# Graph layer on one core: the dense branch in pairs of row tiles between the steps of the edge groups

## The chip, the cores and the metric

One core of one Trainium2 chip. The time is the device time of one execution, in microseconds (us); several executions are given by their median. Engines by the names of the profile: PE is TensorE (PEld its weight loads), DVE is VectorE, ACT is ScalarE, POOL is GpSimd, SP is SyncE with its DMA queue. All arithmetic of the parts treated here is in 32-bit floats.

## The reference

3125 nodes with 256 features, 53125 edges sorted by target node `src` (the row that is summed into).

```python
xn = layernorm(x)
agg = segment_sum(edge_weight[:, None] * xn[dst], src, 3125)      # sparse branch
x1 = x + agg @ gnn_W.T + gnn_b + mix(xn)                          # mix: dense branch
# mix: q, k, v = xn @ Wq, Wk, Wv (8 heads); Q, K = elu(q) + 1, elu(k) + 1
#      KV = sum over all nodes of K (x) v;  msg = (Q KV) / (Q . sum K + eps)
#      m = layernorm(msg @ Wm) * g1 + b1;  h = relu(concat(xn, m) @ W1) @ W2
#      result xn + layernorm(h) * g2 + b2
n3 = layernorm(x1)
# 16 experts, hidden 512, the best 2 of softmax(n3 @ gate_w + gate_b) per node
out = x1 + sum over the 2 chosen of gate * ((silu(n3 @ w1[e]) * (n3 @ w2[e])) @ w3[e])
```

## The kernel before

The nodes lie in 25 row tiles of 128 (NT). The running sum `agg` of all tiles stays on chip. The program has these stages, each engine with its own written-out queue:

1. Start: norm of x, keys, KV, and `y = xn @ gnn_W.T`, stored in DRAM as `y_rows`.
2. **Thirteen edge groups** (NG = 13, `add_up(g)`), each of 32 edge tiles of 128 edges that were sorted on chip. POOL gathers the 32 tiles of `y_rows` of the next group while this one runs (L582). A group has 56 steps: 32 row steps, in which DVE writes a weighted one-hot matrix (`hot_row`, L1064), PE multiplies it with the gathered tile (L733) and DVE adds the result to the tile's own bin of `agg` (`evict_row`, L1076); then 24 cross steps for edges that fall in another bin (`hot_cross` L1069, PE L748), where DVE adds the results of two steps at once (`evict_pair`, L1082). DVE makes the hot matrix of step t + 4 (LEAD = 4) ahead of the eviction of step t. The eviction of t waits for the product of step t | 1. PE can thus be at most four steps ahead, and four PSUM banks take the products.
3. Between these steps groups 0 to 10 sort the edges of group g + 2: on DVE `count_bins` after step 2, `find_places` after step 16, `make_records` in four chunks (L982, L988), and `make_list` after the last step; on ACT `slot_hot` for each chunk (L392, L394); on PE `prefix` after step 12 and `reorder` of the chunks after steps 28, 34, 42 and 50 (L658). Groups 11 and 12 have no sorting.
4. **The dense stage**: five turns of five tiles (U = 5): `query`, `attend`, `turn_msg`, `merge`, `turn_n1`, `hidden` (L799), `hidden_down` (L807) on PE, the norms and products on DVE (L1181 to L1211) and ACT. The third norm and the expert gate (L628, L820) of turn i - 1 run inside turn i.
5. Routing on DVE, then 64 expert tiles (bound by weights from DRAM and PE), the way back and the output.

The waits are semaphores that each engine raises after its instruction; every engine goes strictly through its queue in order. Instructions that `beside`-like conditions place "after step t" stand in the queue behind that step's matmul (PE) or eviction (DVE).

Of the kernel before, what the change touches and what calls it, by code (L numbers as in the profile page):

```python
# [22 lines left out]
def gps_layer(nc, x, src, dst, edge_weight, gnn_W, gnn_b, Wq, Wk, Wv, Wm, W1, W2, g1, b1, g2, b2,  # L23
# [35 lines left out]
    assert NT == U * TURNS and GE * NG == COLS and 0 < LAST_ROW <= COLS and ETILES % WS == 0  # L59
# [6 lines left out]
    with ExitStack() as ctx:  # L66
# [46 lines left out]
        stat = sb("stat", [P, 3, U, 10])  # L113
# [39 lines left out]
        tok = ring(C, U, 0)  # L153
        feat = ring(C)
        neg = ring(C)
        wide = ring(2 * C)
        n3 = ring(C)
        n3T = ring(C, 2)
# [58 lines left out]
        ring_q, ring_qneg, ring_qexp, ring_qelu = sem("ring_q"), sem("ring_qneg"), sem("ring_qexp"), sem("ring_qelu")  # L217
        ring_att, ring_msg, ring_msgT, ring_msgT_sb = sem("ring_att"), sem("ring_msg"), sem("ring_msgT"), sem("ring_msgT_sb")
        ring_mm, ring_n1, ring_n1T, ring_n1T_sb = sem("ring_mm"), sem("ring_n1"), sem("ring_n1T"), sem("ring_n1T_sb")
        ring_h, ring_h_sb, ring_h2, ring_h2_read = sem("ring_h"), sem("ring_h_sb"), sem("ring_h2"), sem("ring_h2_read")  # L220
        ring_x1 = sem("ring_x1")
        ring_n3, n3_stored, ring_n3T, ring_n3T_sb, ring_gate, logits_made = sem("ring_n3"), sem("n3_stored"), sem("ring_n3T"), sem("ring_n3T_sb"), sem("ring_gate"), sem("logits_made")
        ring_var = [sem(f"ring_var{n}") for n in range(3)]
        ring_std = [sem(f"ring_std{n}") for n in range(3)]
# [10 lines left out]
        def ready(t):  # L235
            return t + 1 + U

        def free(t):
            return t + 1

        def tile_of(a, i, j):
            return a[:].rearrange("p (a b) c -> p a b c", b=U)[:, bass.ds(i, 1), j, :].rearrange("p a c -> p (a c)")

        def xnT_of(k, i, j):
            return xnT[:, k, :].rearrange("p (a b c) -> p a b c", b=U, c=P)[:, bass.ds(i, 1), j, :].rearrange("p a c -> p (a c)")
# [22 lines left out]
        def _(sp):  # L268
            sp.sem_inc(n3_stored, 16)
# [42 lines left out]
            def store_n3(i):  # L312
                sp.wait_ge(ring_n3, ready(i * U + U - 1))
                if i < TURNS - 1:
                    sp.dma_start(n3_tiles[:, i * U:(i + 1) * U, :], n3[:, :, :]).then_inc(n3_stored, 16)
                else:
                    sp.dma_start(n3_tiles[:, i * U:NT - 1, :], n3[:, 0:U - 1, :]).then_inc(n3_stored, 16)
                    sp.dma_start(n3_rows[(NT - 1) * P:N, :], n3[0:LAST, U - 1, :]).then_inc(n3_stored, 16)

            n3_tiles = n3_rows[0:(NT - 1) * P, :].rearrange("(t p) c -> p t c", p=P)  # L320
            for i in range(TURNS):
                store_n3(i)
# [14 lines left out]
            sp.wait_ge(n3_stored, 16 + 16 * TURNS + 16)  # L337
# [37 lines left out]
        def _(act):  # L375

            for s in (ring_qexp, ring_msgT_sb, ring_n1T_sb, ring_h_sb, ring_n3T_sb, *ring_std):
                act.sem_inc(s, U)
            act.sem_inc(e_silu, 2)
            act.wait_ge(consts_ready, 1)  # L380
            def x_roots(i):
                own = slice(i * U, (i + 1) * U)
                act.wait_ge(var_ready, i + 1)
                act.activation(x_root[:, 0, own], x_stat[:, own, 7], ACT.Sqrt, bias=epsc[:, 0:1]).then_inc(std_ready, 1)
# [56 lines left out]
            act.wait_ge(evicted, NG * EVICTS)  # L441

            def q_exp(i, j):
                act.wait_ge(ring_qneg, ready(i * U + j))
                act.nop(nofuse=True)
                act.activation(neg[:, j, :], neg[:, j, :], ACT.Exp).then_inc(ring_qexp, 1)

            def copy_out(i, j, produced, b, to, done):
                act.wait_ge(produced, ready(i * U + j))
                act.nop(nofuse=True)  # L450
                act.activation(to, bank[b][:, 0:C], ACT.Copy).then_inc(done, 1)

            def n3_turned(i, j):
                copy_out(i, j, ring_n3T, 5 + j % 2, n3T[:, j % 2, :], ring_n3T_sb)

            def std(n, i, j):
                act.wait_ge(ring_var[n], ready(i * U + j))
                act.nop(nofuse=True)
                act.activation(stat[:, n, j, 8:9], stat[:, n, j, 7:8], ACT.Sqrt, bias=epsc[:, 0:1]).then_inc(ring_std[n], 1)

            def n1_turned(i, j):
                act.wait_ge(ring_n1T, ready(i * U + j))
                act.nop(nofuse=True)
                for k in range(KC):
                    last = act.activation(feat[:, j, k * P:(k + 1) * P], bank[j][:, k * P:(k + 1) * P], ACT.Identity,
                                          scale=g1c[:, k:k + 1], bias=b1c[:, k:k + 1])
                last.then_inc(ring_n1T_sb, 1)

            def hidden(i, j):
                act.wait_ge(ring_h, ready(i * U + j))  # L470
                act.nop(nofuse=True)
# [975 lines left out]
```

## Time and profile before

| | us |
|---|---|
| median of 3 runs | 1556.02 (1554.13 to 1560.62) |
| the profiled execution | 1556.67 |
| its span | 1554.9 |
| PE busy | 1216.0 |
| DVE busy | 959.5 |
| POOL busy | 578.6 |
| ACT busy | 357.8 |
| edge groups, first hot matrix of group 0 to last eviction | 174.97 to 864.89 |
| dense stage, to the end of the addition that makes the logits | 864.90 to 1105.91 |

Rows of the timeline give the start in us, the busy time in us, engine, line, operation, tiles, count, and in square brackets the idle time before and what ended it. A 32-bit matmul leaves two records, so that x10 at L748 is five steps.
### The profile page before, as it was taken

The numbers are of one execution on the slowest core, as the hardware profiler recorded it, in microseconds if no ns is written. First come the engines' busy times: TensorE is split into PE (matmuls) and PEld (weight loads), VectorE is DVE, ScalarE is ACT, GpSimd is POOL, SyncE is SP. The second block draws the span as 40 slices with busy tenths as digits, with TensorE's granted clock in tenths as the row PEclk, the third lists the DMA queues.
The fourth block names the chain that finished last, engine by engine and source line by source line (L and its number), as shares of the span: only waits on it lengthen the run. The fifth ranks groups of instructions, "written<-read, shape, count | busy, mean of one in ns | idle before, by whom it ended". The sixth has DMA issues, their size and how long they took to land.

```text
span 1554.9 us, 24067 instructions
## 1 busy us (share of the span) xinstructions
PE 1216.0 (78%) x7172; PEld 1016.4 (65%) x7172; DVE 959.5 (62%) x2681; ACT 357.8 (23%) x881; POOL 578.6 (37%) x587
## 2 busy tenths in 40 slices
PE   0589786776777677677789999999339999999990
PEld 0466565664555555455554788998229999999990
DVE  2962378898889888888989565544752222222225
ACT  0445231232033123213300333334111111111110
POOL 1420477666547545644743000000033333333320
PEclk9789877998999999899999999999559999999995
DMA  3211233222223222222321000000058999999967
GB/s 115 69 35 34 70 104 99 89 89 82 71 69 103 68 66 88 85 65 69 104 68 47 1 2 17 17 17 17 15 179 285 332 333 329 335 332 335 338 219 254
DMA packets 118264, 196.07 MB, mean 126 GB/s; under 512 B 13420, under 2 KB 67498, under 8 KB 118186
## 3 DMA queue, kind: packets, MB, share of 16 engines
q1 hardware_dynamic: 92074, 123.82, 23.7%
q0 software_dynamic: 26112, 71.34, 14.4%
q8 instruction: 33, 0.54, 0.1%
q14 instruction: 45, 0.37, 0.1%
HBM read 177.12 MB, written 17.99 MB: 125 GB/s over the span
## 4 chain that ended last, share of the span: by engine, by line
PE 59%; DVE 21%; issue 6%; DVEq 6%; DMA 3%; POOL 2%; SPq 2%; ACT 1%; ACTq 0%; POOLq 0%
PE psum L891 15%; PE psum L733 8%; PE psum L901 7%; PE psum L748 6%; PE psum L799 6%; PE psum L658 5%; DVE agg L1076 4%; PE psum L807 3%; DVE agg L1082 2%; PE psum L679 2%; DVE record L988 2%; POOL arena L582 2%; DVE in_tile L982 2%; DVE hot L1064 1%; DVEq L1091 1%
## 5 line engine op out<-in xcount | busy, mean ns | idle before, releaser
L582 POOL DMA_INDIRECT arena<-y_rows,gather_i x416 | 406.5, 977 | 334.0 <-DVEq L1011 129.6
L733 PE MATMUL psum<-arena,hot 128*128 128x256 f32 x832 | 270.2, 468 | 137.5 <-DVE hot L1064 79.0
L733 PEld LDWEIGHTS psum<-arena,hot 128*128 128x128 f32 x832 | 172.7, 228 | 224.3 <-DVE hot L1064 121.8
L392 ACT ACTIVATE in_slot<-iota,place_f 128x128 f32<-128x128 f32 x416 | 127.0, 387 | 452.4 <-DVE place_f L977 397.7
L748 PE MATMUL psum<-arena,hot 128*128 x624 | 161.7, 394 | 38.4 <-DVE hot L1069 34.9
L1076 DVE TENSOR_TENSOR agg<-psum,agg 128x256 f32 x416 | 175.8, 423 | 19.7 <-PE psum L733 18.2
L891 PEld LDWEIGHTS psum<-arena 128*128 128x128 f32 x1536 | 181.0, 194 | 4.9 <-issue 2.5
L891 PE MATMUL psum<-arena 128*128 128x128 f32 x1536 | 181.5, 277 | 2.0 <-DVE arena L1373 2.0
L1380 DVE TENSOR_TENSOR arena<-psum,arena 128x512 f32<-128x512 f32 x64 | 44.2, 691 | 202.8 <-PE psum L891 202.8
L748 PEld LDWEIGHTS psum<-arena,hot 128*128 128x128 f32 x624 | 108.9, 190 | 80.4 <-issue 70.4
L1064 DVE TENSOR_SCALAR hot<-iota,node_in_bin,weight 128x128 f32<-128x128 f32 x416 | 145.4, 355 | 24.3 <-issue 24.0
L605 POOL DMA_INDIRECT chosen_rows<-arena,back_at x64 | 63.3, 989 | 219.5 <-DVE arena L1387 214.7
L595 POOL TENSOR_TENSOR xnT<-xnT,token 128x1600 bf16<-128x1600 bf16 x2 | 10.5, 5272 | 302.3 <-DVE xnT L1349 302.3
L658 PE MATMUL psum<-record,in_slot 128*128 128x96 f32 x832 | 108.9, 288 | 13.4 <-DVE record L988 13.4
L1082 DVE TENSOR_TENSOR agg<-psum,agg 128x512 f32<-128x512 f32 x156 | 106.5, 683 | 20.8 <-PE psum L748 20.5
L658 PEld LDWEIGHTS psum<-record,in_slot 128*128 128x128 f32 x832 | 106.5, 203 | 16.1 <-DVE record L988 13.8
L524 ACT ACTIVATE arena<-psum 128x512 f32<-128x512 f32 x64 | 38.2, 597 | 335.0 <-PE psum L891 335.0
L1069 DVE TENSOR_SCALAR hot<-iota_all,node,weight 128x128 f32<-128x128 f32 x312 | 97.7, 350 | 8.2 <-issue 8.1
L901 PE MATMUL psum<-arena 128*128 128x256 f32 x384 | 90.8, 379 | 0.0
L901 PEld LDWEIGHTS psum<-arena 128*128 128x128 f32 x384 | 69.2, 190 | 7.4
L600 POOL DMA_INDIRECT xnT<-n_rows,token_of x64 | 62.1, 971 | 28.7 <-issue 18.9
L988 DVE TENSOR_TENSOR record<-in_tile,edge 128x256 f32<-128x256 f32 x156 | 64.6, 469 | 3.9
(199 smaller groups left out, 1612.5 us busy)
## 6 DMA issues: line engine op xcount, KB each, us to landing
arena<-in_L_ffn_w_dram SPq DMA_DIRECT2D x144, 512.0 KB, 5.8
xnT<-in_L_ffn_w_dram SPq DMA_DIRECT2D x48, 512.0 KB
arena<-y_rows,gather_i POOLq DMA_INDIRECT x416, 2.7
arena<-chosen_rows SPq DMA_DIRECT2D x8, 640.0 KB, 8.8
agg<-in_x_dram SPq DMA_DIRECT2D x4, 640.0 KB, 11.1
y_rows<-arena SPq DMA_DIRECT2D x4, 640.0 KB, 3.5
n_rows<-arena SPq DMA_DIRECT2D x4, 640.0 KB
out_dram<-agg SPq DMA_DIRECT2D x4, 640.0 KB
```

What stands on the lines that cost most here:

```text
L392: act.activation(in_slot[k % 2][:, c, :], iota[:, :], ACT.Abs, bias=place_f[:, k * CH + c:k * CH + c + 1])
L582: pool.indirect_dma_start(rows[h][:, t, :], None, y_rows, bass.IndirectOffsetOnAxis(ap=gather_i[h][:, t:t + 1], axis=0)).then_inc(gathered ...
L658: last = pe.matmul(in_order, in_slot[k % 2][:, c, :], record[k % 2][:, c, :, :].rearrange("p f t -> p (f t)"), start=(k == 0 and c == 0), ...
L733: pe.matmul(bank_of(g, t // 2)[:, (t % 2) * C:(t % 2 + 1) * C], hot[:, n % HOTS, :], rows[h][:, t, :], start=True, stop=True).then_inc(met, 1)
L748: pe.matmul(bank_of(g, unit)[:, (b % 2) * C:(b % 2 + 1) * C], hot[:, n % HOTS, :], rows[h][:, bass.ds(row_of[b], 1), :].rearrange("p t c - ...
L891: last = pe.matmul(bank[b][:, m * P:(m + 1) * P], w[s][:, k * EH + m * P:k * EH + (m + 1) * P], e_xT[:, h, k * P:(k + 1) * P], start=(k == ...
L901: last = pe.matmul(bank[6 + h][:, 0:C], e_hid[:, h, k * P:(k + 1) * P], e_w3[s][:, k * C:(k + 1) * C], start=(k == 0), stop=(k == EHC - 1))
L988: last = dve.tensor_tensor(record[k % 2][:, :, f, :], in_tile[:, :, :], edges_of(edge[:, f, :], g, k).unsqueeze(2).to_broadcast([P, CH, GT ...
L1064: dve.tensor_scalar(hot[:, n % HOTS, :], iota[:, :], node_in_bin[g % 2][:, t:t + 1], weight[g % 2][:, t:t + 1], ALU.is_equal, ALU.mult).th ...
L1069: dve.tensor_scalar(hot[:, n % HOTS, :], iota_all[:, (b + 1) * P:(b + 2) * P], node[g % 2][:, bass.ds(col, 1)], weight[g % 2][:, bass.ds(c ...
L1076: dve.tensor_tensor(own, bank_of(g, t // 2)[:, (t % 2) * C:(t % 2 + 1) * C], own, ALU.add).then_inc(evicted, 1)
L1082: dve.tensor_tensor(own, bank_of(g, GT // 2 + a), own, ALU.add).then_inc(evicted, 1)
```

## The change

The dense branch, up to the residual into `agg`, leaves its stage and goes in pairs of tiles (12 pairs and one single) into the 13 groups: pair g between the steps of group g, at places written out in `beside` on PE and on DVE and in one loop on ACT. It uses PSUM banks 4 to 6, and matmuls are 256 wide where the two tiles share a weight. The elu takes its negative part by two ACT instructions. KV is finished after step 6 of group 0. The sort's PE parts move from steps 28, 34, 42, 50 to 28, 36, 46, 54 and its DVE records from 22, 26, 35, 43 to 22, 27, 35, 45. The third norm and the gate become a stage of their own behind the last group, tile by tile. Lines of the old dense stage are all removed.

```diff
+        q_neg, q_elu = wky[:, 0, :], wky[:, 1, :]
+        tok = wv[:, :, :]
+        feat = sb("feat", [P, KC, 2 * P])
+        relu_h = sb("relu_h", [P, HC, 2 * P])
...
# ACT
-            for g in range(2, NG):
-                for k in range(CHUNKS):
-                    slot_hot(g, k)
+            for g in range(NG):
+                sorts = g + 2 < NG
+                query_exp(g)              # Relu(-q), drain, Exp(-that): both tiles
                 act.preload_act_table(ACT.Sqrt)
+                message_turned(g)         # bank 4 -> feat
+                std(0, g)
+                if sorts: slot_hot(g + 2, 0)
+                n1_turned(g)              # bank 4 -> feat, two instructions
+                if sorts: slot_hot(g + 2, 1)
+                hidden_relu(g, 0)
+                hidden_relu(g, 1)
+                if sorts: slot_hot(g + 2, 2)
+                std(1, g)
+                if sorts: slot_hot(g + 2, 3)
+                if g + 1 < NG:
+                    act.preload_act_table(ACT.Exp)
...
# PE: beside(g, step) stands behind the matmul of each step
+            def query(i):
+                w = len(pair_of(i)) * P
+                if i >= 1:
+                    pe.wait_ge(d_down_read, 2 * i)
+                for m in range(KC):
+                    for k in range(KC):
+                        last = pe.matmul(bank[4][:, m * w:(m + 1) * w], wq[:, k, m * P:(m + 1) * P], xnT[:, k, 2 * i * P:2 * i * P + w],
+                                         start=(k == 0), stop=(k == KC - 1))
+                last.then_inc(d_q, 1)
...
+            def hidden(i, m):             # 4 matmuls of 256 columns for each m
+                for k in range(2 * KC):
...
+            def down(i, j):
+                if j == 0:
+                    pe.wait_ge(d_relu, 2 * i + 2)
...
+            def beside(g, step):
+                sorts = g + 2 < NG
+                if step == 0: query(g)
+                if step == 9: attend(g)
+                if step == 12 and sorts: prefix(g + 2)
+                if step == 17: turn_tok(g, d_msg, d_msgT)
+                if step == 20: merge(g)
+                if step == 28 and sorts: reorder(g + 2, 0)
+                if step == 30: turn_tok(g, d_n1, d_n1T)
+                if step == 33: hidden(g, 0)
+                if step == 34: hidden(g, 1)
+                if step == 36 and sorts: reorder(g + 2, 1)
+                if step == 38: hidden(g, 2)
+                if step == 40: hidden(g, 3)
+                if step == 44: down(g, 0)
+                if step == 46 and sorts: reorder(g + 2, 2)
+                if step == 48 and len(pair_of(g)) == 2: down(g, 1)
+                if step == 54 and sorts: reorder(g + 2, 3)
...
# PE behind the groups
+            for t in range(NT + 2):
+                if t < NT: turn_n3(t)     # waits n3_ready; bank t % 4
+                if t >= 2: gate(t - 2)    # bank 7
...
# DVE: beside(g, step) stands behind the eviction of each step
+            def beside(g, step):
+                sorts = g + 2 < NG
+                if step == 2 and sorts: count_bins(g + 2)
+                if step == 4: query_elu(g)            # one 128x512 instruction
+                if step == 6 and g == 0: keys_and_values()
+                if step == 11: message(g)
+                if step == 16 and sorts: find_places(g + 2)
+                if step == 21: pair_stats(0, g, d_merged, 5)
+                if step == 22 and sorts: make_records(g + 2, 0)
+                if step == 25: first_norm(g)
+                if step == 27 and sorts: make_records(g + 2, 1)
+                if step == 35 and sorts: make_records(g + 2, 2)
+                if step == 45 and sorts: make_records(g + 2, 3)
+                if step == 51: pair_stats(1, g, d_down, 4)
+                if step == 55: residual(g)
...
# DVE behind the groups
+            for i in range(TURNS + 1):
+                if i < TURNS:
+                    x_stats(TURNS + i)
+                if i >= 1:
+                    x_root_of(TURNS + i - 1)
+                    for t in range((i - 1) * U, i * U):
+                        dve.tensor_scalar(n3[:, t, :], agg[:, t, :], x_stat[:, t, 6:7], x_root[:, 1, t:t + 1],
+                                          ALU.subtract, ALU.mult).then_inc(n3_ready, 1)
+            dve.wait_ge(gated, NT)
+            dve.tensor_tensor(logits[:, :, :], bank[7][:, 0:NT * NE].rearrange("p (t e) -> p t e", e=NE),
+                              gate_row[:, :].unsqueeze(1).to_broadcast([P, NT, NE]), ALU.add)
```

(The one-line conditions above stand in two lines each in the kernel.)

## Rows read from the trace of the kernel before

**Rows 1.** Windows by stage: length, busy us by engine, then PEclk, DMA share, GB/s.
```profile
175.00:248.00 73.00, 50.37 (x194) 38.29 (x194) 51.83 (x154) 13.91 (x36) 55.63 (x58) 0.75 0.34 104
...
247.87:792.80 544.93, 398.87 (x1860) 304.98 (x1860) 482.63 (x1370) 139.07 (x360) 319.33 (x326) 0.91 0.26 79
792.80:829.26 36.46, 32.94 (x112) 17.66 (x112) 33.89 (x100) 0.00 (x0) 27.59 (x29) 1.00 0.35 105
829.26:864.90 35.64, 31.58 (x106) 16.29 (x104) 33.00 (x96) 0.00 (x0) 1.90 (x2) 1.00 0.04 12
864.90:1105.91 241.01, 226.92 (x1650) 209.15 (x1650) 125.16 (x480) 94.83 (x236) 0.00 (x0) 0.98 0.04 14
```

**Rows 2.** Timeline of DVE, group 4 and the start of group 5.
```profile
410.94 0.34 DVE L1064 TENSOR_SCALAR hot<-iota,node_in_bin,weight 128x128 f32<-128x128 f32 x1 [1.26 <-issue]
...
433.19 0.34 DVE L1064 TENSOR_SCALAR hot<-iota,node_in_bin,weight 128x128 f32<-128x128 f32 x1
...
435.55 0.34 DVE L1064 TENSOR_SCALAR hot<-iota,node_in_bin,weight 128x128 f32<-128x128 f32 x1
...
437.41 0.43 DVE L1064 TENSOR_SCALAR hot<-iota,node_in_bin,weight 128x128 f32<-128x128 f32 x1
...
459.50 0.69 DVE L1082 TENSOR_TENSOR agg<-psum,agg 128x512 f32<-128x512 f32 x1 [0.62 <-PE psum L748]
...
461.73 0.68 DVE L1082 TENSOR_TENSOR agg<-psum,agg 128x512 f32<-128x512 f32 x1
...
465.31 0.35 DVE L1064 TENSOR_SCALAR hot<-iota,node_in_bin,weight 128x128 f32<-128x128 f32 x1 [1.26 <-issue]
```

**Rows 3.** Timeline of PE, the end of group 4: a reorder and steps behind it.
```profile
457.08 1.92 PE L658 MATMUL psum<-record,in_slot 128*128 128x96 f32 x16
458.84 2.35 PE L748 MATMUL psum<-arena,hot 128*128 x10
461.02 1.89 PE L733 MATMUL psum<-arena,hot 128*128 128x256 f32 x8
```

**Rows 4.** The chain that ended last, in the dense stage: start, us, records.
```profile
891.74 7.15 PE psum L799 x64
898.88 8.65 PE psum L807 x40
```

**Rows 5.** Groups of instructions by line and form, 864 to 1106.
```profile
L1181 DVE BATCH_NORM_STATS2 stat<-psum 128x6 f32<-128x256 f32 x50 | 21.4, 428 | 34.8 <-PE psum L807 34.0 <-issue 0.8
L1199 DVE TENSOR_SCALAR arena<-psum,stat 128x256 f32<-128x256 f32 x25 | 12.9, 518 | 0.4
L1156 DVE SCALAR_TENSOR_TENSOR arena<-psum,tiny 128x128 f32<-128x128 f32 x50 | 12.2, 286 | 1.9
```

**Rows 6.** Timeline of ACT in group 4: the one-hot work of one sort chunk.
```profile
433.72 2.43 ACT L392 ACTIVATE in_slot<-iota,place_f 128x128 f32<-128x128 f32 x8
436.22 1.06 ACT L394 ACTIVATE in_slot<-in_slot 128x1024 f32<-128x1024 f32 x1
```

**Rows 7.** Timeline of PE after idle time, in groups 4 and 0.
```profile
430.45 4.34 PE L733 MATMUL psum<-arena,hot 128*128 128x256 f32 x12 [4.19 <-DVE hot L1064]
```
```profile
216.43 3.73 PE L658 MATMUL psum<-record,in_slot 128*128 128x96 f32 x16
219.95 2.43 PE L733 MATMUL psum<-arena,hot 128*128 128x256 f32 x6
```

**Rows 8.** Timeline of DVE in the start: statistics and norm of five tiles.
```profile
61.34 1.72 DVE L935 BATCH_NORM_STATS2 x_stat<-agg 128x6 f32<-128x256 f32 x5
...
65.52 3.15 DVE L982 TENSOR_TENSOR in_tile<-place_i,iota 128x256 f32<-128x256 int32 x1
```

**Rows 9.** Timeline of PE, the gates of two tiles at the dense stage's end.
```profile
1101.37 0.87 PE L820 MATMUL psum<-gw,arena 128*128 128x16 f32 x4
...
1102.55 0.87 PE L820 MATMUL psum<-gw,arena 128*128 128x16 f32 x4
```

**Rows 10.** Windows of the same stretch.
```profile
1100.00:1102.00 2.00, 2.00 (x12) 1.93 (x11) 1.52 (x7) 0.89 (x4) 0.00 (x0) 0.50 0.00 0
1102.00:1104.00 2.00, 2.00 (x12) 2.00 (x12) 0.57 (x2) 0.63 (x3) 0.00 (x0) 0.50 0.03 9
```

More of the change, by code:

```diff
@@ L448, in copy_out @@
[L448 to L471, printed above, removed]
-                act.activation(wide[:, j, :], bank[j][:, :], ACT.Relu).then_inc(ring_h_sb, 1)
@@ L498, in _, with query_exp @@
[L498 to L505 removed]
+            def query_exp(i):
+                act.wait_ge(d_q, i + 1)
+                w = KC * len(pair_of(i)) * P
+                act.activation(q_neg[:, 0:w], bank[4][:, 0:w], ACT.Relu, scale=-1.0)
+                act.drain()
+                act.activation(q_neg[:, 0:w], q_neg[:, 0:w], ACT.Exp, scale=-1.0).then_inc(d_exp, 1)
@@ L508, in _ @@
+            act.preload_act_table(ACT.Exp)
             act.wait_ge(logits_neg, 1)
@@ new lines, in attend @@
+            def attend(i):
+                w = len(pair_of(i)) * P
+                pe.wait_ge(d_elu, i + 1)
+                if i == 0:
+                    pe.wait_ge(kvd_ready, 1)
+                for j in range(len(pair_of(i))):
+                    for m in range(KC):
+                        last = pe.matmul(bank[5 + j][:, m * (P + HPC):(m + 1) * (P + HPC)], q_elu[:, m * w + j * P:m * w + (j + 1) * P],
+                                         KVd[:, m, :], start=True, stop=True)
+                last.then_inc(d_att, 1)
@@ new lines, in down @@
+            def down(i, j):
+                if j == 0:
+                    pe.wait_ge(d_relu, 2 * i + 2)
+                for k in range(HC):
+                    last = pe.matmul(bank[4][:, j * C:(j + 1) * C], relu_h[:, k, j * P:(j + 1) * P], w2[:, k, :],
+                                     start=(k == 0), stop=(k == HC - 1))
+                if j == len(pair_of(i)) - 1:
+                    last.then_inc(d_down, 1)
+            def beside(g, step):
+                sorts = g + 2 < NG
+                if step == 0:
+                    query(g)
+                if step == 9:
+                    attend(g)
+                if step == 12 and sorts:
+                    prefix(g + 2)
+                if step == 17:
+                    turn_tok(g, d_msg, d_msgT)
+                if step == 20:
+                    merge(g)
+                if step == 28 and sorts:
+                    reorder(g + 2, 0)
+                if step == 30:
+                    turn_tok(g, d_n1, d_n1T)
+                if step == 33:
+                    hidden(g, 0)
+                if step == 34:
+                    hidden(g, 1)
+                if step == 36 and sorts:
+                    reorder(g + 2, 1)
+                if step == 38:
+                    hidden(g, 2)
+                if step == 40:
+                    hidden(g, 3)
+                if step == 44:
+                    down(g, 0)
+                if step == 46 and sorts:
+                    reorder(g + 2, 2)
+                if step == 48 and len(pair_of(g)) == 2:
+                    down(g, 1)
+                if step == 54 and sorts:
+                    reorder(g + 2, 3)
```

494 lines of the change are left out of this document (197 added, 297 removed).

## The prediction

> **What bounds the kernel now.** I read the windows by stage first, then the timelines of DVE, PE and ACT through one group, then the chain of waits in the dense stage. The ten groups 1 to 10 take 544.9 us, 54.5 us each, with DVE busy 482.6 and PE 398.9 [rows 1]. DVE sets their pace: a row step costs it 0.62 us (435.55 to 437.41 are three steps) [rows 2], a step on PE 0.44 us (2.18 us for the five behind the reorder) [rows 3]. PE is limited by the hot matrices, which come only four steps ahead. Where PE has a block of its own of 1.76 us, the reorder, that lead does not cover it quite: DVE then waits 0.62 us [rows 2, 3]. So a block is free up to some 1.15 us and is paid above it, unless DVE has a block of its own at the same place. Groups 11 and 12, with no sort, take 36.5 and 35.6 us. The dense stage takes 241.0 us, PE busy 226.9 of it [rows 1]: there PE is the bound. From the logits on nothing is changed.
>
> **What is removed.** The whole stage, 241.0 us.
>
> **What is added on PE per pair.** Rows give 7.15 us for 32 matmuls of 128 columns, 0.22 each, and 8.65 us for 20 of 256 columns, 0.44 each (0.436 from start to start) [rows 4]. Per pair: query 4 x 0.44 = 1.75; attend 4 x about 0.23 = 0.9; two times four transposes 0.9; merge 1.75; hidden 16 x 0.44 = 7.0; down 8 x 0.44 = 3.5. Sum 15.8 us, the same work as before, since width halves the count and doubles each.
>
> **What is added on DVE per pair.** Hot and eviction last 0.34 and 0.42 us and cost 0.62 together [rows 2], so an instruction costs its duration less some 0.07. Elu, 128x512, as an eviction of that size: 0.6. Message: four of 0.286 [rows 5], two small ones, a reciprocal and drains: 1.35. Statistics, two of 0.43 [rows 5] and two aggregates: 1.05, twice. First norm, two of 0.52 [rows 5] and a reciprocal: 1.1. Residual, four of the norm's kind, reading PSUM or two operands, a reciprocal, three drains: 2.0. Sum 7.2 us; from 6.5 to 8.
>
> **The walk through a sorted group.** G is its first hot matrix.
>
> *Row steps.* Before, step 21 is over at G + 22.25 (433.19 against 410.94) [rows 2]. Elu, message and the first statistics make that G + 25.3; call it T. Query stands behind PE's step 0, while DVE is still in residual and list of the group before. Attend is 0.9 and within the lead. Merge stands behind step 20, which PE reaches while DVE is in `find_places`, where PE idles 4.19 us today [rows 7]. These three I take as hidden, with 0.3 us for attend where PE's clock is low. If that cover is gone, merge costs 0.6 and attend at half clock 0.7.
> Then DVE: step 22 and the first records 2.36 [rows 2], three steps, first norm 1.1, two steps, second records 1.74 (2.36 less a step): step 28 begins at T + 8.3, and the hot of step 33 is out at T + 9.7. PE has step 33 done at T + 10.1.
>
> *Cross steps.* Here PE gets four hidden blocks (7.0), two reorders (3.5) and two downs (3.5) between steps 33 and 51, beside 18 steps of 0.436 (7.85): 21.8 us. DVE needs 1.11 for two of these steps (459.50 to 461.73 are four) [rows 2], so 18 x 0.555 and two records of 1.7, 13.4 us. DVE's work no longer sets the pace; PE's does, and there is nothing to hide its blocks behind. Step 51 is done at T + 32.0.
> Now the new chain of waits. DVE evicts (0.2 + 0.6), takes the second statistics (1.15), ACT the root (0.4), and only behind it in ACT's queue stands `slot_hot` of the fourth chunk, 3.56 us [rows 6]: T + 37.9. PE has done steps 52 to 54 at T + 33.3 and waits 4.6 us with the last reorder; behind it stand step 55 and all of the next group. After 4.19 us of idle time PE's clock is low: six steps take 4.34 us at 430.45, the rate of L733 being 0.44 elsewhere [rows 3, 7], and a reorder at the low clock takes 3.52 us (216.43 to 219.95) where it takes 1.76 at the high one [rows 3, 7]. I take 3.3 for it, the ends being 1.76 and 3.52: T + 41.2; step 55 T + 41.6; its eviction starts at T + 41.8. From the start of a last eviction to the next group's first hot are 3.58 us (461.73 to 465.31) [rows 2], and the residual adds 2.0: T + 47.4. The group lasts 25.3 + 47.4 + 0.3 = 73.0 us, against 54.5: 18.5 more. Ten of them: 185.
>
> **The other groups.** Group 0 has the same chain, but DVE is idle some 21 of its 73 us [rows 1], mostly for gathers, and elu, message and KV fall in there: 5 us less, 13.5. Group 11 has no `slot_hot` and no reorder: 4.1 on DVE in the row steps, 0.5 for merge, now without cover; from step 33 PE needs 18 x 0.436 + 10.5 = 18.3 us where DVE needs 10.5 and had to wait for nothing; then statistics and two pairs of steps, residual 2.0 and 1.0 for register loads that the drain no longer lets run ahead: 51.9 against 36.5, 15.5 more. Group 12 has one tile: 42.5 against 35.6 with its residual, 6.9 more.
>
> **The stage that stays.** Five tiles' statistics and norm take DVE 4.18 us (61.34 to 65.52) [rows 8]; all 25 tiles some 21. The first normed tile comes some 5.0 us after the residual: two blocks of statistics of 2.2, which the queue has ahead of it, a reciprocal and one norm. A tile costs PE 1.18 us (1101.37 to 1102.55) [rows 9] with the clock at 0.50, though PE was busy 2.00 of 2.00 us there [rows 10]. PE will have idled some 7 us before, so I take that price: 5.0 + 25 x 1.18 + 0.3 and 0.6 for the logits = 35.3 us. If the clock came back at once PE would need about 0.65 per tile and DVE would bound it: 24. The Trainium skill, "TensorE: Matmul & The Clock Gate", section "What's actually happening", says that sustained activity of PE releases the throttle. By that rule the stage gets the high clock after its first tiles. The window at 1102 doesn't bear that out for this mix of transposes and 16-column matmuls: 0.50 with PE busy throughout [rows 10].
>
> **The sum.** 13.5 + 185 + 15.5 + 6.9 + 35.3 = 256.2 added, 241.0 removed: 15.2 us more. The profiled execution took 1556.7 (span 1554.9), 0.6 above the median of 1556.0; so 1571.9 there, and 1571 as a median. SP's stores of the third norm are the same five and wait for nothing new; the expert weights start behind the routing as now.
>
> The change breaks even where a sorted group lasts (241.0 - 71.2) / 10 = 17.0 us more, 71.5 us. My 73.0 is near that, so the sign is far from sure.
>
> **Rivals.**
> *A, as walked:* 1571, with its own range 1558 to 1588 (1.5 us per group either way). Chance 0.50.
> *B, more waits in the row steps:* attend and query at low clock, merge not covered, the first norm late for step 30. For it: windows of 0.50 follow each pause now; against it: most blocks stand where DVE is busy. 2.5 us per group, 1596. Chance 0.15.
> *C, the high clock in the last stage only:* 11 us less, 1560. For it the rule on sustained activity, against it [rows 10]. The Trainium skill's page named above is its source. Chance 0.11.
> *D, the high clock there and at the last reorder:* 15 more off, 1545. Against it is that each 4.19 us pause is followed by slow steps. Chance 0.12.
> *E, the other side: PE's blocks hide.* If the four steps of lead and the pauses of PE (146 us in groups 1 to 10 [rows 1]) took in the blocks of the cross steps, only DVE's 7.2 us would stay per group, 61.7; that is 113 us less, 1458, and some 8 less in group 11: 1450. It is decided at 71.5 us per group: a third of the way, 3.5 us less (the root not holding up `slot_hot`), gives 1536. For it stands that PE's sum, 39.9 + 15.8 = 55.7 us, is below 73; against it the 0.62 us that even one 1.76 us block costs. Chance 0.12, nearly all near 1536.
>
> About 0.5% is what a measurement of this kernel can tell from no change: 1548 to 1564. Slower: most of A (0.46) and B, 0.61. Within: the rest of A, C and a little of D: 0.16. Faster: D and E, 0.23. The range leaves out B's upper part and E's: 1539 to 1596.
>
> **What would show it.** A sorted group of 73 us, G to G. PE nearly without gaps from step 33 to 51, DVE waiting there for the products of the cross steps and not the other way round. A gap of 4 to 5 us on PE ahead of the fourth reorder, ended by ACT's `slot_hot`, and a reorder of over 3 us behind it. PEclk 0.50 through the stage of norm and gate, 35 us long. It is wrong if the PE blocks find cover, if ACT reaches the fourth `slot_hot` earlier, if the clock stays high, or if row steps stretch.

## The result and the profile after

The kernel after takes 1602.04 us in the median (1595.97 to 1605.82, 9 runs), the kernel before 1554.84 (1552.62 to 1560.62, 10 runs on the same chips): ratio 1.0292, 95% interval 1.027 to 1.0314. It is slower, as forecast, but by three times as much: the profiled execution took 1601.4 us (span 1599.6), 44.7 us of span more where the sum gave 15.2, and it lies outside the range of 1539 to 1596.

The windows by stage (columns as in [rows 1], which they answer to; the first is part of group 0, from 187 on; its first hot matrix is at 175.26; then groups 1 to 10, 11, 12 with its residual, and norm and gate):
```profile
187.00:264.52 77.52, 60.02 (x260) 48.09 (x260) 54.84 (x167) 20.00 (x47) 52.62 (x54) 0.85 0.30 91
264.52:1019.63 755.11, 593.44 (x2660) 474.19 (x2660) 549.98 (x1611) 207.55 (x471) 313.66 (x320) 0.88 0.19 56
1019.63:1072.47 52.84, 44.22 (x192) 34.09 (x192) 40.91 (x124) 6.29 (x12) 29.40 (x31) 0.97 0.27 80
1072.47:1116.26 43.79, 36.21 (x158) 25.78 (x156) 36.91 (x110) 3.79 (x8) 0.00 (x0) 0.96 0.00 1
1116.26:1151.62 35.36, 29.73 (x150) 29.57 (x150) 20.06 (x81) 12.06 (x31) 0.00 (x0) 0.50 0.27 91
```
Groups 1 to 10 last 75.5 us each, where the walk gave 73.0 and before they took 54.5 [rows 1]. DVE is busy 55.0 us of each, 6.7 more than before. PE is busy 59.3: it took over the dense stage's work, and some of it at the low clock. Neither engine fills the 75.5; a chain through both and ACT does.

The timeline of PE at the end of group 4:
```profile
546.85 1.89 PE L741 MATMUL psum<-w,relu_h 128*128 128x256 f32 x8
548.58 2.75 PE L803 MATMUL psum<-arena,hot 128*128 x12
555.94 3.21 PE L624 MATMUL psum<-record,in_slot 128*128 128x96 f32 x16 [4.61 <-ACT in_slot L377]
558.94 1.09 PE L803 MATMUL psum<-arena,hot 128*128 x2
559.85 0.62 PE L791 MATMUL psum<-arena,hot 128*128 128x256 f32 x2
```
The timeline of ACT at the same place:
```profile
552.04 0.30 ACT L433 ACTIVATE stat<-stat,epsc 128x2 f32<-128x2 f32 x1 [8.05 <-DVE stat L1104]
552.24 2.43 ACT L375 ACTIVATE in_slot<-iota,place_f 128x128 f32<-128x128 f32 x8
554.74 1.06 ACT L377 ACTIVATE in_slot<-in_slot 128x1024 f32<-128x1024 f32 x1
```
And the timeline of DVE:
```profile
550.93 0.75 DVE L1101 BATCH_NORM_STATS2 stat<-psum 128x6 f32<-128x256 f32 x2
551.75 0.25 DVE L1104 BATCH_NORM_AGGREGATE stat<-stat 128x2 f32<-128x6 f32 x2
...
560.07 0.69 DVE L1061 TENSOR_TENSOR agg<-psum,agg 128x512 f32<-128x512 f32 x1 [6.47 <-PE psum L803]
560.68 0.16 DVE L1110 RECIPROCAL stat<-stat 128x2 f32<-128x2 f32 x1
```
This is to be read as one chain: `down`, statistics on DVE, the root on ACT (8.05 us of ACT's time spent waiting for it), only then `slot_hot`, though nothing in it needs the root; PE idle 4.61 us; the reorder at 3.21 us in place of the 1.76 of [rows 3]; and last DVE, which waited 6.47 us for step 55. The whole program has 50.9 us of PE waiting behind `slot_hot`, in 11 waits, and 167.6 us of DVE waiting behind PE's cross steps, this last one among them (line, what it waited for, us in all, times, longest):
```profile
DVE agg L1061 <- PE psum L803: 167.6, 75, 7.0
...
PE psum L624 <- ACT in_slot L377: 50.9, 11, 4.9
```

### The profile page after: what moved, and what is told of

It is laid out like the page before. It is cut to its first block, busy times and chain, and to the rows that moved or that the text cites. A ratio compares the mean times of both kernels' runs of the same rounds, so it can differ in the third digit from the quotient of the medians.

```text
span 1599.6 us, 22065 instructions
## 1 busy us (share of the span) xinstructions
PE 1246.1 (78%) x6692; PEld 1047.2 (65%) x6692; DVE 940.2 (59%) x2584; ACT 362.1 (23%) x818; POOL 579.1 (36%) x587
## 3 DMA queue, kind: packets, MB, share of 16 engines
q1 hardware_dynamic: 92074, 123.82, 22.9%
## 4 chain that ended last, share of the span: by engine, by line
PE 58%; DVE 21%; DVEq 6%; issue 6%; ACT 3%; DMA 3%; SPq 2%; ACTq 0%; POOL 0%; POOLq 0%
PE psum L868 14%; PE psum L803 7%; PE psum L624 7%; PE psum L878 7%; PE psum L791 6%; PE psum L732 6%; DVE agg L1055 5%; PE psum L741 3%; PE psum L645 2%; DVE hot L1043 2%; ACT in_slot L375 2%; DVE record L967 2%; DVEq L1166 1%; DVE place_i L951 1%; PE psum L706 1%
## 5 line engine op out<-in xcount | busy, mean ns | idle before, releaser
L791 PE MATMUL psum<-arena,hot 128*128 128x256 f32 x832 | 276.7, 460 | 119.3 <-DVE hot L1043 82.9
L1061 DVE TENSOR_TENSOR agg<-psum,agg 128x512 f32<-128x512 f32 x156 | 107.2, 687 | 167.7 <-PE psum L803 167.6
L1055 DVE TENSOR_TENSOR agg<-psum,agg 128x256 f32 x416 | 175.5, 422 | 25.7 <-PE psum L791 24.3
L624 PE MATMUL psum<-record,in_slot 128*128 128x96 f32 x832 | 136.3, 333 | 64.4 <-ACT in_slot L377 50.9
L624 PEld LDWEIGHTS psum<-record,in_slot 128*128 128x128 f32 x832 | 129.1, 243 | 73.4 <-issue 58.2
L803 PE MATMUL psum<-arena,hot 128*128 x624 | 163.8, 394 | 10.1 <-DVE hot L1048 10.1
L1043 DVE TENSOR_SCALAR hot<-iota,node_in_bin,weight 128x128 f32<-128x128 f32 x416 | 147.0, 359 | 26.1 <-issue 26.0
L1048 DVE TENSOR_SCALAR hot<-iota_all,node,weight 128x128 f32<-128x128 f32 x312 | 96.2, 345 | 11.2 <-issue 11.1
L1348 DVE COPY arena<-psum 128x256 f32<-128x256 f32 x64 | 27.2, 424 | 60.7 <-PE psum L878 60.7
```

What stands on the lines that cost most here:

```text
L624: last = pe.matmul(in_order, in_slot[k % 2][:, c, :], record[k % 2][:, c, :, :].rearrange("p f t -> p (f t)"), start=(k == 0 and c == 0), ...
L791: pe.matmul(bank_of(g, t // 2)[:, (t % 2) * C:(t % 2 + 1) * C], hot[:, n % HOTS, :], rows[h][:, t, :], start=True, stop=True).then_inc(met, 1)
L803: pe.matmul(bank_of(g, unit)[:, (b % 2) * C:(b % 2 + 1) * C], hot[:, n % HOTS, :], rows[h][:, bass.ds(row_of[b], 1), :].rearrange("p t c - ...
L1043: dve.tensor_scalar(hot[:, n % HOTS, :], iota[:, :], node_in_bin[g % 2][:, t:t + 1], weight[g % 2][:, t:t + 1], ALU.is_equal, ALU.mult).th ...
L1048: dve.tensor_scalar(hot[:, n % HOTS, :], iota_all[:, (b + 1) * P:(b + 2) * P], node[g % 2][:, bass.ds(col, 1)], weight[g % 2][:, bass.ds(c ...
L1055: dve.tensor_tensor(own, bank_of(g, t // 2)[:, (t % 2) * C:(t % 2 + 1) * C], own, ALU.add).then_inc(evicted, 1)
```

## The experiments

All are variants of the kernel after. The start of a sorted group is its first hot matrix; "per group" is the distance from that of group 1 to that of group 11, divided by 10, in the one profiled execution of each. Three kernels with the same code in the groups (root_last, held_tail, wide_between) gave 68.7, 68.7 and 68.5, so 0.3 us per group are not a difference. Whole times scatter more: four executions of root_last lie between 1518.01 and 1527.24. Where one time alone is given, there was one execution.

**root_last: ACT's order.**
```diff
                     slot_hot(g + 2, 2)
+                    slot_hot(g + 2, 3)
                 std(1, g)
-                if sorts:
-                    slot_hot(g + 2, 3)
```

> One edit of the changed kernel: ACT makes the one-hot work of the fourth sort chunk ahead of the second root instead of behind it. Theory (the group's tail is a chain: second statistics, root, fourth slot_hot, last reorder, last eviction, and the reorder runs at the low clock after 4.6 us of idle PE): the gap of 4.6 us and the 1.3 to 1.8 us of slow reorder go, a sorted group falls from 75.5 to about 69.2 us, 11 of them give 69 us, 1533 us in all, below the kernel before. Rival (the PE bound of the cross steps alone sets the group, and the wait is only where slack shows up): the wait moves to another place and the group stays within 1 us of 75.5, 1600 us. Rival (the root becomes late for the residual instead): DVE waits for the root by some 3 us per group, 1565 us.

Measured: 1525.43 us (1518.01 to 1527.24), ratio to before 0.9787, interval 0.9752 to 0.9822; 68.7 us per group. The timeline of PE shows the last reorder without a gap ahead of it and at the high clock:
```profile
522.27 2.75 PE L802 MATMUL psum<-arena,hot 128*128 x12
524.86 1.92 PE L623 MATMUL psum<-record,in_slot 128*128 128x96 f32 x16
526.62 0.62 PE L802 MATMUL psum<-arena,hot 128*128 x2
```
Behind it DVE goes on without a wait: eviction, residual, list. One line moved in ACT's queue is worth 6.8 us per group (4.8 up to the start of the last reorder, 2.0 from there to the last eviction), and with it the change is 2.1% faster than the kernel before. It lands below the 71.5 us at which the change breaks even.

**lean_pe: less of PE's work.**
```diff
-                for k in range(2 * KC):
-                    ... start=(k == 0), stop=(k == 2 * KC - 1)
+                last = pe.matmul(..., w1[:, KC, m * P:(m + 1) * P], feat[:, 0, 0:w], start=True, stop=True)
```
The same is done in `down`.

> Leaves work out: of the 4 matmuls of each hidden block and of each down block only one is made, 7.85 us of PE per pair. Theory (PE sets the pace in the cross steps, DVE waits): the stretch from step 33 to step 51 falls from 21.9 to about 14 us, a group by 7.8, the sum by 95 us to about 1507. Rival (DVE's added 7.2 us are what a group pays): no change beyond 10 us in the sum.

Measured: 1523.24 us, 69.6 us per group, 5.9 less for 7.8 us of work taken out. Three quarters of PE's blocks come back. The rest is another wait: with less work on PE, the third reorder of groups 1 to 10, and in five of them the second too, now stand waiting for ACT's `slot_hot`, as the fourth does. Here in group 4:
```profile
505.88 2.00 PE L624 MATMUL psum<-record,in_slot 128*128 128x96 f32 x16 [0.83 <-ACT in_slot L377]
...
514.73 2.00 PE L624 MATMUL psum<-record,in_slot 128*128 128x96 f32 x16 [1.21 <-ACT in_slot L377]
```
In groups 1 to 10 these new waits come to 1.7 us per group, of the 1.9 that are missing. The last eviction of group 4 waits 6.47 us, as in the kernel after: the late root is a cause by itself.

**warm_tail: PE kept at work ahead of the last stage.**
```diff
+            for _ in range(8):
+                pe.matmul(bank[6][:, :], w2[:, 0, 0:P], w1[:, 0, :], start=True, stop=True)
             for t in range(NT + 2):
                 if t < NT:
                     turn_n3(t)
```

> Eight matmuls of 512 columns without use, 7 us at the high clock, stand on PE ahead of the first transpose of the last stage, in its 8 us of idle time. If only idle time lowers the clock, it stays at 1.00 through that stage, a tile costs 0.65 on PE, DVE bounds it, and the stage falls from 35.4 to about 25 us (1591). If the mix of transposes and 16-column matmuls does not hold the clock, it falls back to 0.50 within a few us, and the stage falls by 2 to 4 us only. If the clock is raised by this for nothing because the stage has another bound, it stays at 35.4.

Measured: 1601.19 us, within the range of the kernel after. By the traces the logits begin at 1149.80 and not at 1151.05, a stage 1.4 us shorter, below the 2 to 4 of the second case. Windows of its last stage (columns as in [rows 1]):
```profile
1122.00:1126.00 4.00, 2.75 (x26) 2.50 (x25) 3.85 (x18) 2.08 (x7) 0.00 (x0) 1.00 0.49 164
1126.00:1130.00 4.00, 4.00 (x26) 4.00 (x25) 3.85 (x18) 1.65 (x5) 0.00 (x0) 0.58 0.49 164
1130.00:1138.00 8.00, 8.00 (x43) 8.00 (x42) 6.21 (x25) 2.90 (x9) 0.00 (x0) 0.50 0.49 164
```
The first tiles go at the high clock (one takes 0.64 us, 1125.46 to 1126.10), then the clock falls to 0.50. Ahead of the fall PE was not busy throughout: it waited 1.09 us ahead of 1121.44 and 1.25 us ahead of 1125.46 and had 2.75 of 4.00 us of work in 1122 to 1126. The clock falls 1.3 us behind the second wait (near 1126.7, where a transpose goes from 0.42 to 0.67 us). So this run doesn't tell whether the mix or the pauses brought the clock down. What it shows is that the clock stays low from there, with PE busy 8.00 of 8.00 us. The Trainium skill, "TensorE: Matmul & The Clock Gate", section "What's actually happening", ties the high clock to sustained activity. For bringing the clock up, this mix of transposes and 16-column matmuls doesn't agree: 0.50 here from 1130, in the kernel after, and in [rows 10], all with PE busy throughout.

**early_rec: the row steps' work earlier.** `query_elu` and, in group 0, `keys_and_values` at step 1, `attend` at step 6, the second records at step 26.
```diff
-                if step == 9:
+                if step == 6:
                     attend(g)
...
-                if step == 4:
+                if step == 1:
                     query_elu(g)
...
-                if step == 27 and sorts:
+                if step == 26 and sorts:
                     make_records(g + 2, 1)
```

> Two placements: the elu goes from step 4 to step 1 on DVE and attend from step 9 to step 6 on PE, into the pause that count_bins makes (KV of group 0 goes to step 1), and the second records go from step 27 back to step 26, so that the register loads ahead of step 28 have a step to run beside. Theory (the 2.5 us by which a sorted group is longer than forecast are attend at the low clock, about 1.1, the exposed loads, about 0.8, and the rest the slow last reorder): a group falls by 1.5 to 2 us, the sum by 17 to 22. Rival (these waits only use up slack that the fourth reorder's chain swallows): no change of a group, since that chain starts from step 51 and moves with it; this would be seen as the same length with a longer gap elsewhere.

Measured: 1590.36 us, 74.9 us per group, 0.6 less where 1.5 to 2 were expected. `attend` goes ahead of the pause at `count_bins`, and in all ten groups it takes 1.06 us, the high clock's time; in the kernel after it takes 1.12 to 1.97. The stretch from the group's start to T (the first hot matrix behind the first statistics) gets 0.8 us shorter. But the first reorder is slow (3.73 us) in eight of the ten groups, where it is in five of the kernel after, and this takes 0.25 us back. In group 4 it stays fast, and there the first hidden block starts 35.9 us behind the group's start (521.95 against 486.07), in the kernel after 37.4 (528.02 against 490.67):
```profile
488.83 1.06 PE L706 MATMUL psum<-KVd,wky 128*128 128x132 f32 x8
...
549.88 3.70 PE L624 MATMUL psum<-record,in_slot 128*128 128x96 f32 x16 [4.61 <-ACT in_slot L377]
```

**root_early: both orders.** The edits of root_last and early_rec.

> The fourth slot_hot ahead of the second root, and with it elu at step 1, attend at step 6, keys and values at step 1, the second records at step 26. Theory (the two edits act at different places, so their effects add): 1525 less the 11 us that the early places gave by themselves, 1515 us, 68.0 us per sorted group. Rival (the early places only moved a wait that the late reorder then set again): with the late wait gone they are worth more, up to 1.5 us per group, 1508. Rival (in a group bound by PE's sum they are worth nothing): 1522 to 1526.

Measured: 1519.89 us (1519.11 to 1520.35), ratio 0.9771 (0.9755 to 0.9787), 68.2 us per group. Per group the early places give 0.6 us again, in both cases about twice what kernels of one code differ by; the sum over the whole (5.5 us between medians) isn't clear of the scatter of root_last, whose range covers that of root_early. What they seemed to give in group 0 does not come again: it ends at 264.52 in the kernel after, 260.93 in early_rec, 255.68 in root_last and 255.86 here. `attend` takes 1.06 us in all ten groups, and the first reorder 3.73 us in all ten.

**root_lean: less of PE's work, without the late wait.** The edits of root_last and lean_pe.

> The fourth slot_hot ahead of the second root, and PE's hidden and down products with one matmul of four only (the output isn't the reference's): this takes 7.8 us of PE's work and the late wait out of a group. Theory (from step 33 to 51 PE's work sets the pace, then the chain of ACT): each alone gave 6.8 and 5.9 us per group; both together give their sum as long as DVE does not take over. DVE has 61.7 us of its own per group, so I expect 62.5 to 64 us per group and 1455 to 1475 us. Rival (both remove the same wait): no more than the larger one alone, 68 us per group, 1515 to 1525.

Measured: 1453.89 us, 63.1 us per group. 6.8 and 5.9 alone give 12.7 together, and 12.4 came: ACT's order and PE's sum are two separate causes. At 63.1 us the group is near DVE's own 61.7. Here too PE waits for `slot_hot` at the middle reorders, 22.9 us in 21 waits. The waits of DVE behind the cross steps fall to a ninth:
```profile
DVE agg L1057 <- PE psum L799: 19.2, 21, 1.1
```

**held_tail: wide products among the gates.** The edit of root_last, that of warm_tail, and
```diff
                 if t >= 2:
                     gate(t - 2)
+                if t % 2 == 1:
+                    pe.matmul(bank[6][:, 0:C], w2[:, 0, 0:P], w1[:, 0, 0:C], start=True, stop=True)
```

> The fourth slot_hot ahead of the second root, and in the stage of norm and gate eight useless products of 512 columns in PE's idle time and one of 256 columns behind every second tile. If such wide products among the narrow ones keep the granted clock at 1.00, a tile costs PE 0.62 + 0.22 = 0.84 us in place of 1.17: 25 tiles 8 us less, 1517 us. Rival (the transposes and gates pull the clock down all the same): a tile costs 1.17 + 0.44, 11 us more, 1536 us, PEclk 0.50 in the windows.

Measured: 1517.80 us. Windows of this stage in held_tail:
```profile
1048.00:1056.00 8.00, 8.00 (x67) 7.50 (x66) 7.69 (x33) 3.64 (x10) 0.00 (x0) 1.00 0.49 164
1056.00:1064.00 8.00, 8.00 (x68) 7.60 (x67) 2.73 (x9) 4.02 (x11) 0.00 (x0) 1.00 0.48 155
```
and in root_last:
```profile
1048.00:1056.00 8.00, 8.00 (x42) 8.00 (x42) 7.69 (x34) 2.87 (x8) 0.00 (x0) 0.50 0.49 164
```
The same tiles, PE busy throughout in both, once at 1.00 and once at 0.50. The logits begin at 1066.36 in place of 1073.19, though the stage began 0.2 us later: work that nobody needs makes it some 7 us shorter. The expected 8 are nearly there. The whole time, 1517.80, is just outside the range of root_last; the effect is read from the traces.

**wide_between: the same without the warm start.**

> The fourth slot_hot ahead of the second root, and in the stage of norm and gate only the products of 256 columns behind every second tile; PE's 8 us idle ahead of it stay empty, so the clock is low when the stage begins. Theory (what wide products do is keep a clock that is already high): the clock stays at 0.50 and a tile costs 1.17 + 0.44 us, 11 us more than without them, 1536 us. Rival (wide products bring the clock back by themselves): the high clock after some tiles and 0.84 us per tile from there, 1517 to 1520 us.

Measured: 1534.17 us, as the theory had it (1536), and 0.50 in its windows to the end:
```profile
1056.00:1068.00 12.00, 12.00 (x54) 11.02 (x52) 3.13 (x10) 3.00 (x9) 0.00 (x0) 0.50 0.25 86
```
Here these products kept a high clock, and did not bring back a low one.

**fill_pause: PE kept at work in the row steps.**
```diff
+                if g >= 1 and sorts and (step == 6 or step == 20):
+                    for _ in range(5):
+                        pe.matmul(bank[6][:, 0:C], w2[:, 0, 0:P], w1[:, 0, 0:C], start=True, stop=True)
```

> The fourth slot_hot ahead of the second root, and five useless products of 256 columns (2.2 us at the high clock) on PE in each of its two pauses in the row steps of groups 1 to 10, behind steps 6 and 20. Theory (the low clock behind these pauses lengthens attend and the first reorder, 1.0 and 1.8 us of PE's time per group, and at least attend's part is on the path): 0.5 to 1.5 us less per group, 1510 to 1520 us. Rival (the extra work comes late and delays the hot steps behind it): 1 us more per group or so, 1535. Rival (the row steps have slack for either): 1525.

Measured: 1522.17 us, 68.4 us per group. The clock stays at 1.00 from 461 to 490 in group 4, and `attend` takes 1.06 us in all ten groups. The gain is 0.4 us per group against root_last and 0.1 against wide_between: none that is clear of the differences between kernels of one code. The reason is the first reorder, which is slow in all ten groups, behind a later pause:
```profile
488.69 1.41 PE L793 MATMUL psum<-arena,hot 128*128 128x256 f32 x4 [1.58 <-DVE hot L1045]
490.06 0.50 PE L621 MATMUL psum<-meets,ones 25*128 25x32 f32 x2
490.49 3.73 PE L623 MATMUL psum<-record,in_slot 128*128 128x96 f32 x16
```
The low clock was moved from one block to the other, not removed, and neither is free, as the table of stretches below shows. The rival "the row steps have slack for either" is not borne out, though its time is the one that came.

**x_part: PE's work moved into a pause.** The edit of root_last, and the four matmuls of hidden blocks 2 and 3 that read the normed x go behind merge:
```diff
+            def hidden_x(i):
+                for m in (2, 3):
+                    for k in range(KC):
+                        pe.matmul(bank[6][...], w1[:, k, m * P:(m + 1) * P], xnT[...], start=(k == 0), stop=False)
...
                 if step == 20:
                     merge(g)
+                    hidden_x(g)
```
This kernel and the next leave one thing out: with a start at each block, the normed x's part of block 2 is lost.

> The fourth slot_hot ahead of the second root, and those four matmuls of the last two hidden blocks that need only the normed x (1.75 us of PE's time) moved from steps 38 and 40 to step 20, behind merge, where PE waits for find_places. Theory (PE's work between steps 33 and 51 sets the pace there, and the pause in the row steps is free cover): 1.75 us less in each of groups 1 to 10, and about as much in 0 and 11, 67.0 us per group, 1525 - 20 = 1505 us. Rival (the pause is not free, the matmuls run there at the low clock and push the rows behind step 20 back): no gain, 1520 to 1527. Rival (it also holds the clock for the first reorder): 1500.

Measured: 1506.90 us, 67.0 us per group, 1.7 less for the 1.75 us moved. The pause was free cover: from the first hidden block to the last reorder it is 21.4 us in place of root_last's 23.3, and the stretches ahead of it have not grown (37.4 and 37.3 us).

**best: all that gained.** root_early, held_tail and x_part.

> All that gained, together: the fourth slot_hot ahead of the second root, elu, attend, keys and values and the second records early, four matmuls of the hidden blocks at step 20, and the wide products in the last stage. If the effects add: 1520 - 7 - 18 = 1495 us, 0.961 of before. Rival (with PE's bound eased, the row steps set the pace and the early places and step 20 gain the same time): 1503.

Measured: 1489.87 us (1487.27 to 1507.17), ratio 0.9616 (0.9574 to 0.9658), 66.2 us per group. Four of the six executions took 1487 to 1490 us and two 1506 and 1507; why is open. If the effects only added, 1495 was expected; the median is 5 us below.

**best_one_start: the same, with its sums whole.**
```diff
-                                  start=(k == 0), stop=False, skip_group_check=True)
+                                  start=(m == 2 and k == 0), stop=False, skip_group_check=True)
```

> As best, but the start flag stands only at the first of the four matmuls moved to step 20. In x_part and best each of the two blocks that share the bank had its own. Theory: a start makes the bank forget what the first block had summed there, so those two kernels left half of the third hidden block's sum out of the output; the number, size and place of all matmuls are the same, so the time is too: 1490 us, 0.961 of before, 66.2 us per sorted group. Rival (the flag costs or saves time): off by more than 3 us.

Measured: 1491.43 us (1486.95 to 1492.81), ratio to before 0.9571, interval 0.955 to 0.9593; 66.2 us per group. This is the version to keep, 4.3% faster than the kernel before, from the same change that lost 2.9%. Its window over the last stage has the high clock too:
```profile
1020.00:1036.00 16.00, 16.00 (x133) 15.09 (x133) 10.57 (x42) 7.54 (x21) 0.00 (x0) 1.00 0.48 159
```

## Why the prediction was right, and where it was wrong

**The step that failed** is the length of a sorted group, "the group lasts 25.3 + 47.4 + 0.3 = 73.0 us": it lasts 75.5. Ten of them make 25.1 of the 29.5 us that are missing. The rest: group 0 3.1, group 11 0.9 (52.8 against 51.9), group 12 1.3 (43.8 against 42.5), the last stage 0.1 (35.4 against 35.3), and 1.0 less behind the logits.

**Within the group** the timelines of DVE and PE give five stretches. In us, means over groups 1 to 10, with T as in the prediction (the first hot matrix behind the first statistics):

| stretch | forecast | after | early_rec | root_last | root_early | fill_pause | lean_pe |
|---|---|---|---|---|---|---|---|
| first hot matrix to T | 25.6 | 25.7 | 24.9 | 26.0 | 24.9 | 25.0 | 26.1 |
| T to the first hidden block | 10.1 | 11.5 | 11.8 | 11.3 | 12.0 | 12.1 | 11.3 |
| to the start of the last reorder | 27.8 | 28.1 | 28.0 | 23.3 | 23.2 | 23.2 | 22.1 |
| to the last eviction's start | 3.9 | 4.5 | 4.6 | 2.4 | 2.4 | 2.4 | 4.4 |
| to the next group | 5.6 | 5.7 | 5.7 | 5.7 | 5.7 | 5.7 | 5.7 |
| first reorder slow (3.67 us or more) in | | 5 of 10 | 8 | 3 | 10 | 10 | 4 |

- Of the 2.5 us, 1.4 lie between T and the first hidden block: "PE has step 33 done at T + 10.1". Two terms were put at nothing there, each worth some 0.7 us in the mean. The first is the first reorder at the low clock. The same stretch in groups 4 and 10 of the kernel after:
```profile
517.09 0.31 DVE L1043 TENSOR_SCALAR hot<-iota,node_in_bin,weight 128x128 f32<-128x128 f32 x1
...
519.73 1.40 PE L791 MATMUL psum<-arena,hot 128*128 128x256 f32 x4 [1.58 <-DVE hot L1043]
521.41 2.02 PE L624 MATMUL psum<-record,in_slot 128*128 128x96 f32 x16
...
528.02 1.03 PE L732 MATMUL psum<-xnT,w 128*128 128x256 f32 x4
```
```profile
969.31 0.32 DVE L1043 TENSOR_SCALAR hot<-iota,node_in_bin,weight 128x128 f32<-128x128 f32 x1
...
971.96 1.75 PE L791 MATMUL psum<-arena,hot 128*128 128x256 f32 x4 [1.58 <-DVE hot L1043]
974.19 3.73 PE L624 MATMUL psum<-record,in_slot 128*128 128x96 f32 x16
...
981.34 1.11 PE L732 MATMUL psum<-xnT,w 128*128 128x256 f32 x4
```
  In the five groups with the slow reorder the stretch lasts 12.0 to 12.9 us, in the others 10.6 to 11.1. The kernel before gave little warning: its first reorder is slow in group 0 [rows 7] and takes 2.02 us in nine of groups 1 to 10. The second term is the loading of the 24 registers of the cross columns, which leaves DVE 0.77 us of issue that nothing covers:
```profile
526.10 0.35 DVE L1048 TENSOR_SCALAR hot<-iota_all,node,weight 128x128 f32<-128x128 f32 x1 [0.77 <-issue]
```
- Up to T the mean is right, 25.7 against 25.6, but by two errors that meet. Where `attend` keeps the high clock the stretch lasts 24.9 to 25.0 us (early_rec, fill_pause), less than the 25.3 of the walk. At the low clock `attend` takes 1.97 us, stands behind the pause at `count_bins`, and DVE waits for it, in group 4 0.28 and 1.29 us; T is there 26.4 us behind the group's start. That is more than the 0.3 that was taken and the 0.7 that was named.
```profile
499.00 0.42 DVE L1055 TENSOR_TENSOR agg<-psum,agg 128x256 f32 x1 [0.28 <-PE psum L791]
...
502.25 0.42 DVE L1055 TENSOR_TENSOR agg<-psum,agg 128x256 f32 x1 [1.29 <-PE psum L791]
```
- From the first hidden block to the last reorder the walk is right: 21.9 us up to step 51 against 21.8 in group 4, and PE idle 4.60 to 4.92 us against 4.6. The mechanism, that PE's sum sets the pace and nothing hides its blocks, is what lean_pe (5.9 of 7.8 us, and 1.7 in new waits), x_part (1.7 of 1.75) and root_lean (both causes together) bear out.
- From there to the last eviction 0.6 are missing: the last reorder took 3.70 us in seven of the ten groups (2.98 to 3.37 in the others) against 3.3, and step 55, whose rate was taken as high, was low behind it.
- Residual and list: 5.7 against 5.6.

So the mechanism of the cross steps and of the group's end was right, and there only a price was too low (0.6 of the 2.5 us). What failed are the row steps (1.5 of them): PE's reorder there was counted as hidden whatever the clock, and the register loads were left out, ten times over. Two of the prediction's sums are 0.1 us off by their own terms (group 11's 15.5, the last stage's 35.3), which changes nothing. The 1.0 us for register loads in group 11 has no row; that group came out 0.9 us over.

That the wait for `slot_hot` was worth "3.5 us less" in rival E was too little: without it a group is 6.8 us shorter. The idle time of 4.6 and the low clock of the reorder and of step 55 behind it (2.0 us) go together. root_last is thus rival E's condition fulfilled, by an edit; with 1525 us it is past the 1536 given there.

**The other terms.** Group 0's 3.1 us: it ended at 264.52 where 261.4 was forecast. With ACT's order mended it ends at 255.68 (root_last) and 253.72 (wide_between, the same code there), so this group too was held by the late root, and no run separates its terms further. The last stage came out as summed, at 0.50 throughout, 1.17 us per tile. Rival C (the clock comes back by itself) is refuted by it. Rival D too: the last reorder took 2.98 us or more in every group, where the high clock gives 1.92. Rival B, at 1596, was nearest in number. Of its mechanisms `attend` at the low clock is real; merge is not, in group 4: it stands at 508.93 to 510.8, while DVE is in `find_places`, and PE waits 2.53 us behind it. The first reorder it did not name either.

The sum went with 0.50 for case A, whose own range ended at 1588: 1.5 us per group either way did not cover the terms with the same sign. That the time is slower than before was forecast with 0.61, and for the right reason; that it was so by three times as much is the low clock in the row steps, the late root's price at its dearer end, and group 0.

**What stays open.** Which block of the row steps meets the low clock. In the kernel after groups 2, 4 and 5 have a slow `attend`, 3, 9 and 10 a slow first reorder, 6 and 8 both (77.7 and 76.3 us), group 1 slow products in the first hidden blocks (29.4 us from there to the last reorder in place of 27.9), and 7 nearly none of it (73.9 us); moving or filling the first pause put the cost on the reorder. No run filled the pause ahead of the reorder. By the 1.4 us between slow and fast stretches, an estimate from the groups above, that could be worth another 1 us and more per group.

## What to carry to other kernels

When work is put between the steps of a pipeline, the queue order of the engine that is idle decides as much as the load of the busy ones: look for what stands behind each new wait and put first what doesn't need it (6.8 us in each of ten groups for one line here). When one engine gets less work, look for the next wait that this lays bare (1.7 us per group in lean_pe). A block belongs where its engine pauses today, not where its inputs happen to be ready. And where a sum has a term that recurs ten times and is near the break-even, take each small uncovered wait at its dearer end once, and afterwards read all ten: group 4, read alone, has a fast first reorder and shows nothing of what a slow one costs.

## What the runs showed of the hardware

With a stage of transposes and 16-column matmuls entered at a granted clock of 1.00, the clock fell to 0.50 at 1126.7, behind waits of 1.09 and 1.25 us; PE had been busy 2.75 of 4.00 us in 1122 to 1126 and without a wait since 1125.46 (warm_tail). With a product of 256 columns behind every second tile, and waits of 1.08 and 0.53 us, it stayed at 1.00 (held_tail). The same products did not raise it from 0.50 in 36 us with PE busy throughout (wide_between, 1044 to 1080). At the high level of 2.4 GHz a tile with its share of the useless product costs 0.86 us (1048.81 to 1050.53 for two), at the low level of 1.2 GHz without it 1.17.

A pause of 1.58 us on PE, not only the 4.19 of [rows 7], stood ahead of a reorder at 3.73 us (fill_pause, and group 10 of the kernel after), while in group 4 of the kernel after the same reorder behind the same 1.58 us took 2.02. The length of the last pause alone doesn't tell the clock behind it.

A start flag on one block of a PSUM bank drops what another block of that bank holds of an unfinished sum: with one start per bank the sums of best_one_start are whole, with two those of best lacked a part; the times are equal. The Trainium skill, "PSUM — Partial Sum Buffer", says so in its table of terms (zero region): what the first matmul of a sum clears is the whole bank, of marks and not of data. The runs agree.
